# A routed expert layer: expert number read one tile ahead, result scaled in the next turn of VectorE

### What is the reference?

```python
x = x + _layernorm(attention(_layernorm(x), Wq, bq, Wk, bk, Wv, bv, Wo, bo))      # x: (32, 512, 256)
x = x + _layernorm(ffn(_layernorm(x), ...))

def ffn(x, ...):                                  # D = 256, I = 128, E = 16, TOP_K = 2
    router_logits = sigmoid(x @ gate_w + gate_b)
    expert_values, expert_indices = top_k(router_logits, k=TOP_K)
    expert_values = expert_values / sum(expert_values)
    hg = einsum('bsd,edi->bsei', x, experts_wg)
    hu = einsum('bsd,edi->bsei', x, experts_wu)
    all_outputs = einsum('bsei,eid->bsed', silu(hg) * hu, experts_wd)
    selected = take_along_axis(all_outputs, expert_indices[..., None], axis=2)
    expert_weighted = sum(expert_values[..., None] * selected, axis=2)
    return x + _mlp(x, shared_wg, shared_wu, shared_wd) + expert_weighted
```

### Which lines change?

The expert number of tile t+1 is read on TensorE's queue after the gate and up matmuls of tile t, and ahead of the down matmul of tile t-2; before, tile t's number was read just ahead of its own gate and up matmuls. VectorE scales the result of tile t-2 in its turn t; before, it did that in its turn t+1. The loop is one turn shorter for it.

```diff
+            def name_expert(t):
+                expert[t] = pe.value_load(plan_row[0:1, t // TILES, 0, t % TILES:t % TILES + 1], min_val=0, max_val=E - 1)
+
             def gate_up(t):
-                expert[t] = pe.value_load(plan_row[0:1, t // TILES, 0, t % TILES:t % TILES + 1], min_val=0, max_val=E - 1)
                 pe.wait_ge(turned_out, t + 1)
...
             turn_rows(0)
+            name_expert(0)
             for t in range(2 * TILES + 2):
                 if t >= 2:
                     turn_hidden(t - 2)
...
                 if t < 2 * TILES:
                     gate_up(t)
+                if t + 1 < 2 * TILES:
+                    name_expert(t + 1)
                 if t >= 2:
                     down(t - 2)
...
             take_turned(0)
-            for t in range(2 * TILES + 3):
+            for t in range(2 * TILES + 2):
                 if t + 1 < 2 * TILES:
                     take_turned(t + 1)
...
-                if 2 <= t < 2 * TILES + 2:
+                if t >= 2:
                     name_rows(t - 2)
-                if t >= 3:
-                    take_y(t - 3)
+                    take_y(t - 2)
```

### Where does the old version spend its time?

How to read it: one execution, slowest core, us unless ns; L and a number is a source line. 1 busy time by engine, 2 the same in 40 slices (tenths; PEclk the granted TensorE clock), 3 DMA queues, 4 the chain that set the end, 5 groups by cost and what they waited for, 6 DMA issues and landing times. The chain is left out here.

```text
span 2876.0 us, 62415 instructions
## 1 busy us (share of the span) xinstructions
PE 2601.7 (90%) x19406; PEld 1656.2 (58%) x19406; DVE 1971.8 (69%) x5380; ACT 1492.3 (52%) x3356; POOL 1706.2 (59%) x3032
## 2 busy tenths in 40 slices
PE   3999999999999998899999999998189999999997
PEld 1555555555555555555555555555167776777664
DVE  2677777777777777677777777765256666666787
ACT  1455566555565555566555665555034443444555
POOL 3646666566665665676566665652365555555787
PEclk7999999999999999999999999999599999999999
DMA  6344343443434433544543434431255445444797
GB/s 198 87 118 130 101 128 113 127 132 103 125 114 126 132 107 101 119 134 120 138 122 106 132 106 135 116 94 60 59 156 157 136 134 171 137 134 132 259 348 252
DMA packets 278516, 388.03 MB, mean 135 GB/s; under 512 B 26610, under 2 KB 237170, under 8 KB 275124
## 3 DMA queue, kind: packets, MB, share of 16 engines
q1 hardware_dynamic: 250644, 308.48, 37.6%
q0 software_dynamic: 27552, 75.57, 7.8%
HBM read 193.33 MB, written 172.27 MB: 127 GB/s over the span
## 5 line engine op out<-in xcount | busy, mean ns | idle before, releaser
L783 ACT ACTIVATE probs<-ps_a 128x512 f32<-128x512 f32 (+1 forms) x1408 | 741.4, 555 | 644.7 <-PE ps_a L675 628.9
L874 DVE TENSOR_REDUCE negmax<-ps_d 128x2 f32<-128x768 f32 (+3 forms) x768 | 787.6, 1040 | 310.5 <-PE ps_d L659 300.1
L673 PE MATMUL ps_a<-qs,ks 99*128 99x512 bf16 (+3 forms) x2048 | 530.7, 302 | 35.2 <-ACT probs L783 30.9
L657 PE MATMUL ps_d<-ks,qs 96*128 96x128 bf16 (+3 forms) x2048 | 489.6, 304 | 37.5 <-DVE negmax L874 23.2
L657 PEld LDWEIGHTS ps_d<-ks,qs 96*128 96x128 bf16 x2048 | 199.9, 98 | 340.7 <-DVE negmax L874 79.1
L659 PE MATMUL ps_d<-mask_max,ident_bf 128*128 128x128 bf16 x2048 | 394.0, 221 | 0.0
L675 PE MATMUL ps_a<-mask_exp,ident_bf 128*128 128x128 bf16 x2048 | 387.8, 220 | 0.0
L687 PE MATMUL ps_out<-probs,va 128*32 128x512 f32 (+3 forms) x4096 | 384.4, 448 | 0.0
L1228 POOL DMA_INDIRECT y_dram<-ysb,to_row x286 | 281.4, 984 | 127.9 <-POOL pool_cell L144 118.3
L1299 PE MATMUL ps_gu<-wgu,rows_t 128*128 x1144 | 324.2, 406 | 22.8 <-issue 11.3
L606 POOL DMA_INDIRECT sorted_dram<-h,slot x256 | 249.9, 976 | 84.6 <-issue 84.6
(11 more groups left out here) (181 smaller groups left out, 4946.2 us busy)
## 6 DMA issues: line engine op xcount, KB each, us to landing
qs<-q_stack_dram SPq DMA_DIRECT2D x32, 1536.0 KB, 10.8
rows<-sorted_dram SPq DMA_DIRECT2D x286, 129.0 KB, 2.1
y_in<-y_dram SPq DMA_DIRECT2D x32, 1024.0 KB, 7.9
q_stack_dram<-q_parts SPq DMA_DIRECT2D x64, 384.0 KB, 2.6
x_in<-in_x SPq DMA_DIRECT2D x32, 512.0 KB, 4.2
q_stack_dram<-q_parts SPq DMA_DIRECT2D x64, 256.0 KB, 2.9
x<-in_x SPq DMA_DIRECT2D x32, 512.0 KB, 11.8
h_dram<-h SPq DMA_DIRECT2D x32, 512.0 KB, 3.0
```

Of the source, the lines that this page charges most:

```text
L657: pe.matmul(ps_d[:, number % 2, at:at + width], qs[0:KR, b % 2, h, j * P:(j + 1) * P], ks[0:KR, b % 2, g, 0:width], start=True, stop=False)
L673: pe.matmul(ps_a[:, number % 3, at:at + width], ks[0:KM, b % 2, g, j * P:(j + 1) * P], qs[0:KM, b % 2, g * HG + h0 + k, j * P:T], start=Tr ...
L783: act.activation(probs[:, at:at + nh * width], ps_a[:, number % 3, 0:nh * width], ACT.Exp) \
L874: dve.tensor_reduce(negmax[:, g % 2, j, h0:h0 + nh], src, AX_X, ALU.max, negate=True) \
```

### What were the times without the change?

| | |
|---|---|
| median of 3 runs | 2875.46 us (2874.58 to 2884.74) |
| profiled execution | 2877.83 us, span 2876.0 us |
| busy PE / DVE / ACT / POOL | 2601.7 / 1971.8 / 1492.3 / 1706.2 us |
| share of the chain that ended last, gate and up (L1299) | 10% |
| the same, down (L1313) | 4% |
| gate and up matmuls, first and last start | 2081.7 and 2661.0 us |

### What was predicted before the run?

TensorE's own work was taken to bound the routed phase: from 1.94 to about 1.85 us a tile is 0.09 us, times 286 tiles 26 us; 2875 less 25 gave 2850 us, between 2832 and 2867.

### Faster or slower?

The edit saved 3.1% of the run time.

The changed kernel takes 2789.4 us (median of 4 runs, 2785.65 to 2791.17), the kernel before 2876.57 us beside it: a ratio of 0.969, 95% interval 0.9669 to 0.9711, or 87 us less. 2850 us was forecast, with 2832 to 2867 as the range. The profiled span fell from 2876.0 to 2783.8 us. The routed stage holds 88 of these 92 us: its gate and up matmuls started from 2081.7 to 2661.2 us before (2661.0 us is the last of their weight loads) and start from 2078.2 to 2569.7 us now.

The account below looks back on a forecast made before the run.

Parts of the forecast that it names:

- TensorE's own work sets the pace: In the routed phase TensorE's matmuls, not waits on other engines, were said to set 1.94 us a tile.
- A tile without a gap at 1.88 us: Routed phase, chain of waits: a tile with no gap was said to take 1.12 + 0.43 + 0.11 + 0.22 us.
- the gap that I gave to another tile: 0.25 us of "issue" ahead of another tile's gate and up matmuls, where the queue reads the expert number.
- the floor I forecast, 1.85 us: Routed phase: the pace per tile expected after the change, down from 1.94 us, 0.09 us less over 286 tiles.
- Most of the gain laid to the read: Moving the read behind 1.12 us of queued matmuls was to take off nearly all the gaps.
- a little of the late start of down: Small part of the gain expected at the down matmul, from VectorE freeing the result bank a turn earlier; no separate size.
- VectorE need not wait for down of the same turn: The same turn's down matmul was said to end before VectorE has worked out where the rows go.
- GpSimd below either pace: GpSimd's scatter 0.98, small add 0.18 and about 0.44 between, given as 1.61 us and a turnaround, under both tile paces.
- The way to the other side: Strongest slower case: the read delays down's weight load 0.1 us every tile, and VectorE too, ending near 2890 us; slower 0.10.

### Why was the prediction wrong?

The main cause of the outcome: before the change, a loop over two tiles set the pace of the routed stage. TensorE's queue was held ahead of the down matmuls of a tile until VectorE had scaled the result two tiles older and so freed its bank (the buffer on chip that both use); VectorE did that at the end of its turn, behind a multiply that waits for that turn's gate and up; and gate and up stood in TensorE's queue behind the down that was held. One round took 3.98 us for two tiles. The change does the scaling one tile earlier, the bank is free long before it is wanted (1.47 us in the median), and TensorE runs at close to its own 1.63 us a tile (1.66 over 200 us). That half of the change alone took the kernel from 2880.02 to 2793.53 us (ratio 0.9693), as both halves do (0.969). Doing the scaling in its old turn, but ahead of the multiply, gave 2793.92 us.

- **"TensorE's own work sets the pace": wrong.** It was the step that failed. The chain of waits gave 95% of a stretch of 9 us to TensorE, and I took that for work. But the queue's wait ahead of down ended 0.04 us after VectorE's scaling in 125 of 126 tiles: a loop through VectorE set the pace, 3.98 us for two tiles where TensorE's own matmuls need 3.26. The matmuls already issued covered most of that wait, so it showed as small gaps of "issue" and late weight loads, and the records between them looked like a full engine.
- **A tile without a gap at 1.88 us: wrong by 0.25 us.** I had built it on a gate and up of 1.12 us that came right behind a gap of 0.25: the gap that I gave to another tile stands ahead of this very one. After the change the same four matmuls count 0.87 us on the chain. The piece behind a gap runs from the start of its first matmul, not from the end of the one before, and its weights had not been loaded ahead (the first load starts 0.006 us before its matmul; first two starts 0.31 us apart, later ones 0.22). So the floor I forecast, 1.85 us, still held the gap's price; the real one is 1.63. From about 1.94 a tile, that is 0.31 us and not 0.09, times 286 tiles 89 us and not 26.
- **Most of the gain laid to the read: wrong.** With the read alone moved the kernel took 2837.27 us, 43 less than before, since the read (0.85 us from its start to the weight load of gate and up) was part of the loop. But with the scaling alone moved there was nothing left for it to give: the queue ran ahead, and 0.84 us of reading lay under matmuls already issued. I had named the freed bank as well, yet priced it as "a little of the late start of down".
- **VectorE need not wait for down of the same turn: right.** The scaling stood idle for 0.4 us in 200 us after the change, over 121 tiles.
- **GpSimd below either pace: right, but narrowly.** The terms forecast, 0.98 + 0.18 + 0.44, add up to 1.60 us and not 1.61. After the change its scatter, small add and the pause between take 1.60 us (0.984 + 0.183 + 0.432), under 1.63, and its idle time ahead of the add fell to 0.08 us a tile. By this sum, which no run tests, a faster TensorE would gain little here without a faster scatter.
- **The way to the other side, the read holding back down's weight load and ending near 2890 us: seen in size, all but harmless.** Those weight loads stand still for 9.1 us of "issue" in 200 us (0.08 us a tile), but the down matmuls themselves for 0.4. Idle time alone can hide a gap, as above: on the chain from 2300 to 2312 us two of eight downs count 0.48 and 0.56 us where 0.43 is enough. Yet the kernel with the scaling alone moved, whose read stands ahead of gate and up, is no faster (ratio 0.9693 beside 0.969).

The Trainium skill, "Perfetto Trace Analysis", section "Tensor Engine Instruction (MATMUL, LD_WEIGHTS)", says that the end of a TensorE record is an estimate and no observation, and its section "Identifying the Most-Contended Engine" that matmul busy share is no good measure of how close the engine is to its limit. This case agrees on both: consecutive passes started 0.216 us apart while each record lasted 0.38, and 63 us of "busy" vanished with all 19406 matmuls still there. The reason that the second section gives is that pipelined matmuls look smaller in a trace; here it was the matmuls behind a gap that counted for more, 1.12 us for four and not 0.87.

Left open: no run gave down's result a third bank, which would try the loop from the other side; that the bank held it rests on what the queue waited for, when that wait ended, and the two runs that did the scaling sooner. Open too is whether the read, moved alone into a place that the held queue does not touch, would have given more than 43 us; and what the old place of an early read is worth while the loop stands. The run with the early read in its old place had the loop cut (2792.77 us) and can't say. Why a read takes longer after the change (399 ns in the median, 307 before) no run shows.

### What carries over to other kernels?

Before calling an engine the limit, take the tightest spacing of its own matmul starts in an unbroken run and multiply it out (here 6 x 0.216 + 3 x 0.108 = 1.62 us a tile); if the measured pace is above that, look for the loop, however busy the engine looks. In TensorE's queue here a wait for a free buffer also delayed what stood behind it, a read included (in the round shown the read began 0.62 us after that wait ended): ask when the consumer frees the buffer, and move that ahead of anything which waits for the producer's current tile. Halves of a change that lie in one loop don't add: cutting the loop took all of the 87 us, shortening it by the read 43.

### What did the runs show of the hardware?

A read of a number into a register of TensorE's queue takes 0.30 us at least (307 ns in the median before, 399 after). With its register operations and the queue's next wait it is 0.85 us in the round shown until the weight load of gate and up starts, and 0.88 us in the median from 2150 to 2400 us. Matmuls already issued can cover all of that: with the scaling alone moved the read began 0.025 us after the last pass of gate and up had started, with two passes of down and three turns still to start. The last of these started 0.84 us later, with the next weight load, and no issue showed on the chain.
